# Stage 1 of a two-stage Toeplitz convolution: the later row half as three fp32r products of 128 columns in place of one native fp32 product

## The chip, the cores and the metric

The kernel runs on one core of one Trainium2 chip. The metric is the device time of one execution in microseconds (us); lower is better. Before the change it is 597.12 us, the median of 3 runs (597.02 to 597.23).

## The reference, cut to what matters

`x` has 4 images of 64 channels of 256 x 256 fp32. For each channel a separable two-dimensional filter `k[c] = hx[:, c] outer hy[:, c]` is applied as a linear (not circular) convolution by an FFT of size 512, cut back to 256 x 256, and `x * bias[c]` is added:

```python
k = jnp.einsum('ijk,imk->ijmk', hx, hy)[0]          # filters from two small sine networks
k_f = jnp.fft.rfft2(k, s=(fft_size, fft_size)) / fft_size
u_f = jnp.fft.rfft2(x.astype(jnp.float32), s=(fft_size, fft_size))
y = jnp.fft.irfft2(u_f * k_f, s=(fft_size, fft_size))[..., :L, :L]
out = y + x * bias[:, None, None]
```

## The kernel before, in words

As the filter is an outer product, the kernel works it out as two products with triangular Toeplitz matrices, one along the rows of an image (stage 1, into the PSUM tile `psz`) and one along its columns (stage 2, into `psy`). The Toeplitz matrices of a channel are read as shifted windows of the reversed filter from a small table in DRAM (`load_t`), so a channel has one 128 x 256 matrix per direction; its second half of 128 columns is also the matrix of the later half of the rows, because a later input row reaches only later outputs.

**Precision.** The products are to come out close to fp32. An operand is split into `hi` (rounded to fp32r) and `lo` (what is left, as fp32r), and three fp32r matmuls `hi*hi`, `hi*lo` and `lo*hi` stand for one. `product` (L222 to L226) does that for the earlier row half, with 256 moving columns (L223, L224, L225), and takes the later row half, with 128 moving columns, as one native fp32 matmul of unsplit data (L226). The trace records a native fp32 matmul as two weight loads and two matmuls.

**Work and order.** A "pair" is two images of one channel; there are 64 channels and so 128 pairs. The loop runs 16 iterations of 4 channels (8 pairs, `q` from 0 to 7). Stage 1 of a pair has 4 products (two images `a`, two column halves `jc`). Stage 2 depends on the channel's kind, `KINDS = "DTTT"`: for the first of each four channels (D, 32 pairs) it is 4 more calls of `product` (`stage2_data`, with `z_raw` for the native part); for the others (T, 96 pairs) it is 9 fp32r matmuls of 512 columns (`stage2_filter`, L261 to L263). Stage 1 of all 128 pairs is the same: 512 calls of `product`.

**Engines.** Each has an order written out by hand, one step per pair:

- TensorE (PE): stage 1 of pair q+1, then stage 2 of pair q. `psz`, `psy`, `x_hi`, `x_lo` and the `z` tiles have two slots, by the parity of the pair.
- ScalarE (ACT): for every second pair the split of the next channel's filter (L296, L297), then `x_hi` of pair q+2 (L302), then for each image of pair q+1 the copy of stage 1's result out of `psz` (L310 and L311, or L313).
- VectorE (DVE): the filter's `t_lo` (L385), `x_lo` of pair q+2 (L391), `z_lo` of pair q+1 (L400 or L404), then the output of pair q with the bias term (L417 or L421), which reads `psy`.
- SyncE (SP) issues all DMAs: the store of pair q, and the loads of x and of the next filters one iteration (8 pairs) ahead.

Before the loop the two sine networks are worked out on TensorE, ScalarE and VectorE, with matmuls on a tile of zeros between them (L204), and the filter table goes to DRAM and back; `x_hi` and `x_lo` of the first two pairs are made meanwhile.

```python
pe.matmul(ps, hi, t_hi[:, c, f, :], start=True, stop=False)
pe.matmul(ps, hi, t_lo[:, c, f, :], start=False, stop=False)
pe.matmul(ps, lo, t_hi[:, c, f, :], start=False, stop=False)
return pe.matmul(ps[:, 0:H], raw, t_raw[:, c, f, :], start=False, stop=True)
```

Of the kernel before, what the change touches and what calls it, by code (L numbers as in the profile page):

```python
# [8 lines left out]
F32 = mybir.dt.float32  # L9
F32R = mybir.dt.float32r  # L10
# [3 lines left out]
P = 128  # L14
H = P
# [32 lines left out]
def build_program(nc, x, xt, networks, bias, decay, out, E, ORDER, S):  # L48
# [8 lines left out]
    with ExitStack() as ctx:  # L57
        def sb(name, shape, dt=F32):
            return ctx.enter_context(nc.sbuf_tensor(name, shape, dt))
# [22 lines left out]
        x_raw = sb("x_raw", [P, PAIRS, 2, 2, S])  # L82
        x_side = sb("x_side", [P, 2 * len(TURNED), 2, 2, S])
        y_out = sb("y_out", [P, PAIRS, 2, 2, S])
        x_hi = sb("x_hi", [P, 2, 2, S], F32R)
        x_lo = sb("x_lo", [P, 2, 2, S], F32R)

        z_hi = sb("z_hi", [P, 2, 2, 2, S], F32R)
        z_lo = sb("z_lo", [P, 2, 2, 2, S], F32R)
# [110 lines left out]
        @block.tensor  # L200
        def _(pe):
            def warm_up(count):
                for _ in range(count):
                    pe.matmul(psy[:, 0, 0, :, :], idle[:, 0:P], idle[:, :], start=True, stop=True)  # L204

            pe.wait_ge(idle_ready, 1)
            warm_up(WARM_START)

            pe.wait_ge(nets_landed, 16)
            for l in range(LAYERS + 1):  # L210
                for h, t in enumerate(spans):
                    if l:
                        pe.wait_ge(mlp_sine, 2 * (l - 1) + h + 1)
                    for rows in halves:
                        k = slice(rows.start, rows.start + E) if l == 0 else rows
                        src = zt[k, t] if l == 0 else hidden[k, t]
                        mm = pe.matmul(layer_product(l, h)[rows, :], weights[l][k, :], src,  # L217
                                       start=True, stop=True)
                    mm.then_inc(mlp_product, 1)
                warm_up(WARM_LAYER[l])  # L220

            def product(ps, hi, lo, raw, c, f):  # L222
                pe.matmul(ps, hi, t_hi[:, c, f, :], start=True, stop=False)  # L223
                pe.matmul(ps, hi, t_lo[:, c, f, :], start=False, stop=False)  # L224
                pe.matmul(ps, lo, t_hi[:, c, f, :], start=False, stop=False)  # L225
                return pe.matmul(ps[:, 0:H], raw, t_raw[:, c, f, :], start=False, stop=True)  # L226

            def stage1(i, pair, first=False):
                q = pair % PAIRS
                s, c = q % 2, q // 2  # L230
                pe.wait_ge(x_split, PAIRS * i + pair + 1)
                if first:
                    pe.wait_ge(first_split, 1)
                elif q % 2 == 0:
                    pe.wait_ge(t_split, TURN * i + pair // 2 + 1)
                    pe.wait_ge(t_raw_done, TURN * i + pair // 2 + 1)
                for a in range(2):
                    for jc in range(2):
                        j = slice(jc * P, jc * P + P)
                        mm = product(psz[:, s, a, jc, :], x_hi[:, s, a, j], x_lo[:, s, a, j],  # L240
                                     x_raw[:, q, a, 1, j], c, 0)
                    mm.then_inc(z_product, 1)

            def stage2_data(i, q):
                s, c = q % 2, q // 2
                for a in range(2):
                    pe.wait_ge(z_lo_done, 2 * PAIRS * i + 2 * q + a + 1)
                    for ic in range(2):
                        r = slice(ic * P, ic * P + P)
                        mm = product(psy[:, s, a, ic, :], z_hi[:, s, 0, a, r], z_lo[:, s, 0, a, r],  # L250
                                     z_raw[:, s, a, r], c, 1)
                    mm.then_inc(y_product, 1)

            def stage2_filter(i, q):
                s, c = q % 2, q // 2
                far, near = slice(0, H), slice(H, S)
                pe.wait_ge(z_lo_done, 2 * PAIRS * i + 2 * q + 2)

                def terms(ps, taps, k, start, stop):
                    hi, lo = t_hi[:, c, 1, taps], t_lo[:, c, 1, taps]  # L260
                    pe.matmul(ps, hi, z_hi[:, s, k, :, :], start=start, stop=False)  # L261
                    pe.matmul(ps, lo, z_hi[:, s, k, :, :], start=False, stop=False)  # L262
                    return pe.matmul(ps, hi, z_lo[:, s, k, :, :], start=False, stop=stop)  # L263

                terms(psy[:, s, 0, :, :], near, 0, True, True).then_inc(y_product, 1)
                terms(psy[:, s, 1, :, :], far, 0, True, False)
                terms(psy[:, s, 1, :, :], near, 1, False, True).then_inc(y_product, 1)

            stage1(0, 0, first=True)
            pe.wait_ge(t_split, 1)  # L270
            pe.wait_ge(t_raw_done, 1)

            def iteration(i, last):
                for q in range(PAIRS):
                    if not last or q + 1 < PAIRS:
                        stage1(i, q + 1)
                    if KINDS[q // 2] == "D":
                        stage2_data(i, q)
                    else:
                        stage2_filter(i, q)  # L280

            with pe.Fori(0, ITERS - 1) as i:
                iteration(i, False)
            iteration(ITERS - 1, True)

        @block.scalar
        def _(act):
            for l in range(LAYERS):
                for h, t in enumerate(spans):
                    act.wait_ge(mlp_reduced, 2 * l + h + 1)  # L290
                    nc.scalar.activation(hidden[:, t], reduced[:, t], ACT.Sin).then_inc(mlp_sine, 1)

            def split_t(i, c):
                act.wait_ge(t_landed[c % TURN], 16 * (i + c // TURN + 1))
                k = c % TURN
                nc.scalar.copy(t_hi[:, k, :, :], t_stage[:, k, :, :]).then_inc(t_hi_done, 1)  # L296
                nc.scalar.copy(t_raw[:, k, :, :], t_stage[:, k, :, H:S]).then_inc(t_raw_done, 1)  # L297

            def split_x(i, pair):
                q = pair % PAIRS  # L300
                act.wait_ge(x_landed[q], 16 * (i + pair // PAIRS + 1))
                nc.scalar.copy(x_hi[:, q % 2, :, :], x_raw[:, q, :, 0, :]).then_inc(x_hi_done, 1)  # L302

            def evacuate(i, pair):
                q = pair % PAIRS
                s = q % 2
                for a in range(2):
                    act.wait_ge(z_product, 2 * PAIRS * i + 2 * pair + a + 1)
                    if KINDS[q // 2] == "D":
                        nc.scalar.copy(z_raw[:, s, a, :], backwards(psz[:, s, a, 1, :]))  # L310
                        nc.scalar.copy(z_hi[:, s, 0, a, :], backwards(psz[:, s, a, 0, :])).then_inc(z_hi_done, 1)  # L311
                    else:
                        nc.scalar.copy(z_hi[:, s, :, a, :], psz[:, s, a, :, :]).then_inc(z_hi_done, 1)  # L313

            split_x(0, 0)
            split_x(0, 1)
            act.wait_ge(t_first_landed, 16)
            nc.scalar.copy(t_hi[:, 0, 0, :], t_stage[:, 0, 0, :]).then_inc(first_hi, 1)
            nc.scalar.copy(t_raw[:, 0, 0, :], t_stage[:, 0, 0, H:S]).then_inc(first_hi, 1)
            act.wait_ge(t_landed[0], 16)  # L320
            nc.scalar.copy(t_hi[:, 0, 1, :], t_stage[:, 0, 1, :]).then_inc(t_hi_done, 1)
            nc.scalar.copy(t_raw[:, 0, 1, :], t_stage[:, 0, 1, H:S]).then_inc(t_raw_done, 1)
            evacuate(0, 0)

            def iteration(i, last):
                for q in range(PAIRS):
                    if q % 2 == 0 and not (last and q // 2 + 1 >= TURN):
                        split_t(i, q // 2 + 1)
                    if not last or q + 2 < PAIRS:
                        split_x(i, q + 2)  # L330
                    if not last or q + 1 < PAIRS:
                        evacuate(i, q + 1)

            with act.Fori(0, ITERS - 1) as i:
                iteration(i, False)
            iteration(ITERS - 1, True)

        @block.vector
        def _(dve):
# [48 lines left out]
            def split_x(i, pair):  # L388
                q = pair % PAIRS
                dve.wait_ge(x_hi_done, PAIRS * i + pair + 1)  # L390
                nc.vector.tensor_tensor(x_lo[:, q % 2, :, :], x_raw[:, q, :, 0, :],  # L391
                                        x_hi[:, q % 2, :, :].bitcast(F32), ALU.subtract).then_inc(x_split, 1)

            def split_z(i, pair):
                q = pair % PAIRS
# [106 lines left out]
```

## Time and profile before

| | |
|---|---|
| time before, median of 3 runs | 597.12 us (597.02 to 597.23) |
| the profiled execution's own time | 596.99 us |
| its span in the trace | 595.2 us |
| TensorE busy with matmuls | 588.4 us, 99% |
| TensorE's weight loads | 540.8 us, 91% |
| VectorE busy | 459.8 us, 77% |
| ScalarE busy | 276.4 us, 46% |
| DMA moved | 202.09 MB, mean 340 GB/s |
| granted TensorE clock, mean | 0.999 of full speed |

The span is the time from the first to the last recorded instruction; the execution's own time has 1.8 us more around it. Busy time is the union of an engine's records. Records of one engine can overlap where its work is pipelined: a matmul's record lasts until its last result has drained, so the time that one matmul takes of a stream is read from the starts of neighbours, not from the length of a record. Weight loads (PEld) run beside matmuls and have records of their own.

### The profile page before, as it was taken

The page shows a single profiled execution, that of the slowest core. Times are in us where ns is not written, and L with a number is a line of the kernel's source. Part 1 is how long each engine was busy: PE and PEld are TensorE (multiplying, and loading weights), DVE is VectorE, ACT ScalarE, POOL GpSimd, SP SyncE. Part 2 cuts the span into 40 slices and gives each one's busy share as a digit, 9 for nine tenths or more (in the row PEclk, how much of TensorE's full clock was granted, in tenths as well). Part 3 has the DMA queues.
Part 4 walks back from the last instruction along what each step waited for, and adds up shares of the span by engine and source line. Part 5 has one row for each costly group of instructions (what it writes and reads, how often), then busy time and mean ns, then how long its engine had stood idle before and what let it go on. Part 6 is the DMA issues. An engine that isn't in the chain of part 4 may idle for free.

```text
span 595.2 us, 12550 instructions
## 1 busy us (share of the span) xinstructions
PE 588.4 (99%) x4153; PEld 540.8 (91%) x4153; DVE 459.8 (77%) x745; ACT 276.4 (46%) x585; POOL 0.2 (0%) x4
## 2 busy tenths in 40 slices
PE   8999999999999999999999999999999999999997
PEld 3799999999999999999999999999999999999996
DVE  5487787877878787787877878787787877778785
ACT  2454454454454454454454454454454454454441
POOL 0000000000000000000000000000000000000000
PEclk9999999999999999999999999999999999999999
DMA  4899999999999999999999999999999999999933
GB/s 170 256 394 405 390 331 388 336 348 345 357 379 308 390 342 347 371 319 372 345 368 349 350 380 302 394 333 348 375 329 386 340 357 341 354 378 298 406 159 143
DMA packets 68697, 202.09 MB, mean 340 GB/s; under 512 B 6864, under 2 KB 23504, under 8 KB 68688
## 3 DMA queue, kind: packets, MB, share of 16 engines
q1 hardware_dynamic: 68688, 201.98, 94.4%
q8 instruction: 5, 0.08, 0.1%
q14 instruction: 4, 0.03, 0.0%
HBM read 134.65 MB, written 67.31 MB: 339 GB/s over the span
## 4 chain that ended last, share of the span: by engine, by line
PE 97%; DVE 1%; DMA 1%; ACT 0%; issue 0%; DVEq 0%
PE psz L226 19%; PE psy L261 11%; PE psy L263 11%; PE psy L262 11%; PE psz L223 10%; PE psz L225 10%; PE psz L224 10%; PE psy L226 5%; PE psy L223 3%; PE psy L225 3%; PE psy L224 3%; PE psy L204 1%; DMA t_stage<-filters_reversed 1%; PE psz L217 0%; DMA filters_reversed<-grow 0%; DVE angle L352 0%
## 5 line engine op out<-in xcount | busy, mean ns | idle before, releaser
L313 ACT CAST z_hi<-psz 128x512 fp32r<-128x512 f32 x192 | 112.7, 587 | 227.9 <-PE psz L226 227.9
L226 PE MATMUL psz<-t_raw,x_raw 128*128 128x128 f32 x1024 | 196.5, 273 | 0.0
L404 DVE TENSOR_TENSOR z_lo<-psz,z_hi 128x512 fp32r<-128x512 f32 x192 | 132.5, 690 | 62.4 <-ACT z_hi L313 62.4
L223 PE MATMUL psz<-t_hi,x_hi 128*128 128x256 f32 x512 | 178.3, 348 | 0.5 <-DVE t_lo L429 0.5
L226 PEld LDWEIGHTS psz<-t_raw,x_raw 128*128 128x128 f32 x1024 | 158.7, 191 | 0.0
L421 DVE SCALAR_TENSOR_TENSOR y_out<-x_side,bias_bc,psy 128x512 f32<-128x512 f32 x192 | 142.7, 743 | 14.3 <-PE psy L263 5.2
L225 PE MATMUL psz<-t_hi,x_lo 128*128 128x256 f32 x512 | 144.9, 283 | 0.0
L224 PE MATMUL psz<-t_lo,x_hi 128*128 128x256 f32 x512 | 144.1, 281 | 0.0
L261 PE MATMUL psy<-z_hi,t_hi 128*128 128x512 f32 x288 | 121.5, 422 | 0.0
L263 PE MATMUL psy<-z_lo,t_hi 128*128 128x512 f32 x288 | 113.1, 393 | 0.0
L262 PE MATMUL psy<-z_hi,t_lo 128*128 128x512 f32 x288 | 112.5, 391 | 0.0
L223 PEld LDWEIGHTS psz<-t_hi,x_hi 128*128 128x128 f32 x512 | 97.5, 190 | 4.6 <-issue 0.9
L224 PEld LDWEIGHTS psz<-t_lo,x_hi 128*128 128x128 f32 x512 | 97.9, 191 | 3.8
L225 PEld LDWEIGHTS psz<-t_hi,x_lo 128*128 128x128 f32 x512 | 96.1, 188 | 0.0
L391 DVE TENSOR_TENSOR x_lo<-x_raw,x_hi 128x512 fp32r<-128x512 f32 x128 | 87.6, 685 | 0.1
L302 ACT CAST x_hi<-x_raw 128x512 fp32r<-128x512 f32 x128 | 79.8, 624 | 0.0
L263 PEld LDWEIGHTS psy<-z_lo,t_hi 128*128 128x128 f32 x288 | 54.0, 188 | 12.8
L262 PEld LDWEIGHTS psy<-z_hi,t_lo 128*128 128x128 f32 x288 | 54.5, 189 | 8.5
L261 PEld LDWEIGHTS psy<-z_hi,t_hi 128*128 128x128 f32 x288 | 54.3, 189 | 8.2
L417 DVE SCALAR_TENSOR_TENSOR y_out<-x_raw,bias_bc,psy 128x512 f32<-128x512 f32 x64 | 47.8, 747 | 12.9 <-PE psy L226 12.7
L310 ACT COPY z_raw<-psz 128x256 f32<-128x256 f32 x64 | 23.9, 373 | 67.6 <-PE psz L226 67.6
L400 DVE TENSOR_TENSOR z_lo<-psz,z_hi 128x256 fp32r<-128x256 f32 x64 | 27.1, 424 | 31.4 <-ACT z_hi L311 31.3
(39 smaller groups left out, 454.0 us busy)
## 6 DMA issues: line engine op xcount, KB each, us to landing
x_raw<-x_dram SPq DMA_DIRECT2D x128, 512.0 KB, 6.9
out_dram<-y_out SPq DMA_DIRECT2D x128, 512.0 KB, 6.1
x_side<-x_turned_dram SPq DMA_DIRECT2D x96, 512.0 KB, 7.7
t_stage<-filters_reversed SPq DMA_DIRECT2D x63, 256.0 KB, 7.7
nets<-networks SPq DMA_DIRECT2D x1, 258.0 KB, 2.6
t_stage<-filters_reversed SPq DMA_DIRECT2D x2, 128.0 KB, 3.7
filters_reversed<-grow SPq DMA_DIRECT2D x1, 192.0 KB, 1.9
decay_sb<-decay SPq DMA_DIRECT2D x1, 128.0 KB, 2.4
```

Source lines behind the costliest of these rows:

```text
L223: pe.matmul(ps, hi, t_hi[:, c, f, :], start=True, stop=False)
L224: pe.matmul(ps, hi, t_lo[:, c, f, :], start=False, stop=False)
L225: pe.matmul(ps, lo, t_hi[:, c, f, :], start=False, stop=False)
L226: return pe.matmul(ps[:, 0:H], raw, t_raw[:, c, f, :], start=False, stop=True)
L261: pe.matmul(ps, hi, z_hi[:, s, k, :, :], start=start, stop=False)
L262: pe.matmul(ps, lo, z_hi[:, s, k, :, :], start=False, stop=False)
L263: return pe.matmul(ps, hi, z_lo[:, s, k, :, :], start=False, stop=stop)
L302: nc.scalar.copy(x_hi[:, q % 2, :, :], x_raw[:, q, :, 0, :]).then_inc(x_hi_done, 1)
L313: nc.scalar.copy(z_hi[:, s, :, a, :], psz[:, s, a, :, :]).then_inc(z_hi_done, 1)
L391: nc.vector.tensor_tensor(x_lo[:, q % 2, :, :], x_raw[:, q, :, 0, :], x_hi[:, q % 2, :, :].bitcast(F32), ALU.subtract).then_inc(x_split, 1)
L404: nc.vector.tensor_tensor(z_lo[:, s, :, a, :], psz[:, s, a, :, :], z_hi[:, s, :, a, :].bitcast(F32), ALU.subtract).then_inc(z_lo_done, 1)
L421: nc.vector.scalar_tensor_tensor(out=y_out[:, q, a, :, :], in0=x_side[:, side_slot(q), a, :, :], scalar=scale, in1=psy[:, s, a, :, :], op0 ...
```

## The change

`x_hi` and `x_lo` get room for both row halves, ScalarE and VectorE split both in one instruction each (1024 elements a partition where there were 512), and stage 1 calls a new `split_product` with six fp32r matmuls: the three of 256 columns as before, and three of 128 columns for the later row half. Stage 2 is left as it is. `t_raw` is still made for both directions.

```diff
-        x_hi = sb("x_hi", [P, 2, 2, S], F32R)
-        x_lo = sb("x_lo", [P, 2, 2, S], F32R)
+        x_hi = sb("x_hi", [P, 2, 2, 2, S], F32R)
+        x_lo = sb("x_lo", [P, 2, 2, 2, S], F32R)
...
+            def split_product(ps, hi, lo, c):
+
+                near = slice(0, H)
+                pe.matmul(ps, hi[0], t_hi[:, c, 0, :], start=True, stop=False)
+                pe.matmul(ps, hi[0], t_lo[:, c, 0, :], start=False, stop=False)
+                pe.matmul(ps, lo[0], t_hi[:, c, 0, :], start=False, stop=False)
+                pe.matmul(ps[:, near], hi[1], t_hi[:, c, 0, H:S], start=False, stop=False)
+                pe.matmul(ps[:, near], hi[1], t_lo[:, c, 0, H:S], start=False, stop=False)
+                return pe.matmul(ps[:, near], lo[1], t_hi[:, c, 0, H:S], start=False, stop=True)
...
-                        mm = product(psz[:, s, a, jc, :], x_hi[:, s, a, j], x_lo[:, s, a, j],
-                                     x_raw[:, q, a, 1, j], c, 0)
+                        mm = split_product(psz[:, s, a, jc, :], [x_hi[:, s, a, k, j] for k in range(2)],
+                                           [x_lo[:, s, a, k, j] for k in range(2)], c)
...
-                nc.scalar.copy(x_hi[:, q % 2, :, :], x_raw[:, q, :, 0, :]).then_inc(x_hi_done, 1)
+                nc.scalar.copy(x_hi[:, q % 2, :, :, :], x_raw[:, q, :, :, :]).then_inc(x_hi_done, 1)
...
-                nc.vector.tensor_tensor(x_lo[:, q % 2, :, :], x_raw[:, q, :, 0, :],
-                                        x_hi[:, q % 2, :, :].bitcast(F32), ALU.subtract).then_inc(x_split, 1)
+                nc.vector.tensor_tensor(x_lo[:, q % 2, :, :, :], x_raw[:, q, :, :, :],
+                                        x_hi[:, q % 2, :, :, :].bitcast(F32), ALU.subtract).then_inc(x_split, 1)
```

## Rows read from the trace of the kernel before

**Rows 1.** Page of the whole run: span, busy time by engine, granted clock by 40 slices

```profile
span 595.2 us, 12550 instructions
...
PE 588.4 (99%) x4153; PEld 540.8 (91%) x4153; DVE 459.8 (77%) x745; ACT 276.4 (46%) x585; POOL 0.2 (0%) x4
...
PEclk9999999999999999999999999999999999999999
```

**Rows 2.** Page, the chain that ended last, share of the span by engine, then by line

```profile
PE 97%; DVE 1%; DMA 1%; ACT 0%; issue 0%; DVEq 0%
PE psz L226 19%; PE psy L261 11%; PE psy L263 11%; PE psy L262 11%; PE psz L223 10%; PE psz L225 10%; PE psz L224 10%; PE psy L226 5%; PE psy L223 3%; PE psy L225 3%; PE psy L224 3%; PE psy L204 1%; DMA t_stage<-filters_reversed 1%; PE psz 
```

**Rows 3.** Longest wait, 24 to 590 us: who waited for whom, total, times, longest

```profile
ACT z_hi L313 <- PE psz L226: 227.9, 192, 2.6
```

**Rows 4.** Windows view, 40 to 580 us: length, then busy by PE, PEld, DVE, ACT, POOL

```profile
40.00:580.00 540.00, 540.00 (x3845) 504.75 (x3844) 427.80 (x668) 259.27 (x546) 0.00 (x0) 1.00 0.97 351
```

**Rows 5.** Timeline of the first 28 us: start us, us, engine, line, operation; PEld is the weight load

```profile
1.19 2.31 PE L204 MATMUL psy<-idle 128*128 128x512 bf16 x5 [1.19 <-DVE idle L340]
...
13.67 6.65 PE L204 MATMUL psy<-idle 128*128 128x512 bf16 x30
14.04 1.28 DVE L391 TENSOR_TENSOR x_lo<-x_raw,x_hi 128x512 fp32r<-128x512 f32 x2
...
20.73 0.19 PEld L223 LDWEIGHTS psz<-t_hi,x_hi 128*128 128x128 f32 x1 [0.92 <-issue]
20.77 0.36 PE L223 MATMUL psz<-t_hi,x_hi 128*128 128x256 f32 x1 [0.45 <-DVE t_lo L429]
...
20.84 0.19 PEld L224 LDWEIGHTS psz<-t_lo,x_hi 128*128 128x128 f32 x1
20.96 0.28 PE L224 MATMUL psz<-t_lo,x_hi 128*128 128x256 f32 x1
...
27.72 0.36 PE L223 MATMUL psz<-t_hi,x_hi 128*128 128x256 f32 x1
```

**Rows 6.** Timeline of TensorE alone: a stage 2, then the next pair's stage 1

```profile
301.77 0.48 PE L261 MATMUL psy<-z_hi,t_hi 128*128 128x512 f32 x1
...
302.55 0.40 PE L261 MATMUL psy<-z_hi,t_hi 128*128 128x512 f32 x1
...
303.24 0.39 PE L261 MATMUL psy<-z_hi,t_hi 128*128 128x512 f32 x1
...
303.93 0.28 PE L223 MATMUL psz<-t_hi,x_hi 128*128 128x256 f32 x1
...
304.28 0.39 PE L226 MATMUL psz<-t_raw,x_raw 128*128 128x128 f32 x2
...
306.16 0.48 PE L261 MATMUL psy<-z_hi,t_hi 128*128 128x512 f32 x1
```

**Rows 7.** Groups of weight loads by shape: count, busy us, mean ns of one

```profile
L226 PEld LDWEIGHTS psz<-t_raw,x_raw 128*128 128x128 f32 x1024 | 158.7, 191 | 0.0
...
L223 PEld LDWEIGHTS psz<-t_hi,x_hi 128*128 128x128 f32 x512 | 97.5, 190 | 4.6 <-issue 0.9
...
L204 PEld LDWEIGHTS psy<-idle 128*128 128x128 bf16 x57 | 5.6, 105 | 8.7 <-issue 2.8 <-DVE idle L340 1.2
```

**Rows 8.** Groups of VectorE by shape

```profile
L391 DVE TENSOR_TENSOR x_lo<-x_raw,x_hi 128x512 fp32r<-128x512 f32 x128 | 87.6, 685 | 0.1
...
L400 DVE TENSOR_TENSOR z_lo<-psz,z_hi 128x256 fp32r<-128x256 f32 x64 | 27.1, 424 | 31.4 <-ACT z_hi L311 31.3
```

**Rows 9.** Groups of ScalarE by shape

```profile
L302 ACT CAST x_hi<-x_raw 128x512 fp32r<-128x512 f32 x128 | 79.8, 624 | 0.0
...
L318 ACT CAST t_hi<-t_stage 128x256 fp32r<-128x256 f32 x1 | 0.4, 404 | 5.3 <-DMA t_stage<-filters_reversed 5.3
```

**Rows 10.** Timeline of VectorE in a steady pair

```profile
301.00 0.69 DVE L391 TENSOR_TENSOR x_lo<-x_raw,x_hi 128x512 fp32r<-128x512 f32 x1
...
302.67 0.69 DVE L404 TENSOR_TENSOR z_lo<-psz,z_hi 128x512 fp32r<-128x512 f32 x1 [0.39 <-ACT z_hi L313]
```

## The prediction

> **What bounds the kernel now.** I read the page's head first, to see which engine is full: TensorE is busy 588.4 of 595.2 us, VectorE 77%, ScalarE 46%, at full granted clock in all 40 slices [rows 1]. Then the chain of work that ended last: 97% of it is TensorE, and its largest line is the one that the change takes out of stage 1, L226 on `psz`, with 19% [rows 2]. Then the waits once the loop runs, to see whether TensorE ever starves: the longest in total is ScalarE waiting for TensorE, 227.9 us in 192 waits, and in the windows view TensorE is busy 540.00 of 540.00 us while VectorE has 427.80 and ScalarE 259.27 [rows 3, 4]. So the kernel's time is the sum of what TensorE's instructions take one after another. What counts is each one's step, from its start to the next one's.
>
> **Steps.** A matmul of 256 columns in fp32r: three from 303.93 to 304.28, 0.117 us each. One of 512 columns: three from 302.55 to 303.24, 0.230 us each [rows 6]. A whole `product` call: at the start of the loop the same line L223 starts at 20.77 and at 27.72, with 12 calls between (stage 1 of two pairs, stage 2 of a D pair), so 6.95 / 12 = 0.579 us [rows 5]. The native fp32 product thus takes 0.579 - 3 x 0.117 = 0.228 us. As a check, a T pair lasts from 301.77 to 306.16, 4.39 us, and 4 x 0.579 + 9 x 0.230 = 4.39 [rows 6].
>
> **The change on TensorE.** Taken out: 512 native products (128 pairs x 4), 512 x 0.228 = 117 us. Put in: 1536 matmuls of 128 columns, each with its own weight load of 128 columns. No row shows such a matmul, so its step is bounded. From below: its columns alone, half of the 256-column step, 0.059 us. From above: no row gives 128 columns a longer step than the native product's, 0.228 us. Between them stands the weight load. At 20.73 TensorE comes out of a wait and loads weights for L223 with no matmul running; the next load starts only at 20.84, when the first matmul starts (its record is 0.08 us longer than the others' 0.28, because it opened before its weights were there) [rows 5]. So a load of 128 fp32r columns keeps the loader for 0.11 us, and the next load does not start before the matmul ahead of it has. With 256 columns this is hidden: 0.117 us of matmul covers 0.11 us of load. With 128 columns 0.059 us of matmul covers half, and the load sets the step. I take 0.111 us, four parts of the load's 0.110 and one of the 0.117 at which loads follow each other beside fp32r matmuls. Three of them take 0.333 us where the native product took 0.228: plus 0.105 us a call, and 512 calls give **plus 53.8 us**.
>
> That the load of fp32r is no quicker than that of fp32 is in the groups of weight loads: 190 ns a record for L223 (fp32r), 191 for L226 (native), against 105 for the bf16 tile of zeros [rows 7].
>
> **The change on ScalarE and VectorE.** 128 `x_hi` casts go from 512 to 1024 elements. From 256 elements (404 ns) to 512 (624 ns) a cast grows by 220 ns [rows 9], so 1024 take about 1.06 us: 128 x 0.44 = 56 us more, on an engine with 280 idle us in the 540 us of the loop [rows 4]. The `x_lo` subtractions go from 0.685 us to 0.685 + 2 x (0.685 - 0.424) = 1.21 us [rows 8]: 128 x 0.52 = 67 us more. I cost both at nothing, because TensorE's work hides them. VectorE is busy 427.80 / 540 x 4.45 = 3.53 us of a mean pair of 4.45 us (three of 4.39, one of 8 x 0.579 = 4.63) [rows 4]; with 0.52 more it has 4.05 us in a pair that will last about 4.87. In order of time: `x_lo` made at 301.00 is ready at 301.69 and is first used by the stage 1 that starts at 303.93, 2.2 us later; 0.44 + 0.52 us fit. Behind it stands `z_lo`, of which the second is ready at 303.36 and used at 306.16, 2.8 us later [rows 6, 10]. If the cover were gone, TensorE would wait up to 0.5 us a pair, 64 us in all. Before the loop both `x_lo` are done by 15.32 and the first product starts at 20.77 [rows 5], so about 2.5 us more on ScalarE and VectorE cost nothing. No DMA is added or moved, and the 351 GB/s of the loop, at a DMA share of 0.97 [rows 4], are spread over a longer time. No wait is added. The end is stage 2 alone, as before.
>
> **Sum.** The profiled execution took 596.99 us (595.2 in its span and 1.8 around it), 0.13 us below the median. 596.99 + 53.8 = 650.8; against the median 597.12 + 53.8 = **651 us**.
>
> **Rivals.**
>
> *A. The loads hide, and it gets faster.* Place: the step between two 128-column matmuls. If the next load could start while the one ahead is still waiting for its matmul, or if fp32r loads were as short as the bf16 ones (85 ns shorter by their records), the columns would set the step: 3 x 0.059 = 0.176 us, minus 0.052 a call, minus 27 us: 570 us. VectorE would then have 4.05 us of a pair of 4.24 and still hold; the DMA would have to rise from 351 to 368 GB/s, which could take some of the gain. It decides below a step of 0.228 / 3 = 0.076 us. For it: nothing but that the trace never shows a load pressed by a short matmul of the full array. Against it: the 0.11 us from 20.73 to 20.84, and 190 ns against 105. If half of the load were hidden, the step would be 0.085 us and the time 611. Chance 0.09: 0.06 that it ends faster, 0.01 within the bound, 0.02 slower but short of my range.
>
> The Trainium skill (TensorE: Matmul & The Clock Gate, Back-to-back issue gap) tells of a sustained stream of load and matmul pairs with about 81 ns at 128 columns. By that figure three take 0.243 us, plus 0.015 a call, and the time would be 605 us by that page as an estimate. No run here shows it yet; the 0.11 us between the loads [rows 5] speaks against it for fp32r.
>
> *B. Short fp32r matmuls lose their speed.* Place: the same three instructions. If fp32r keeps its rate only for long moving operands, a 128-column one would cost what the native product costs, 0.228 us: plus 0.456 a call, plus 233 us: 830 us. For it: the smallest fp32r matmul in the trace has 256 columns [rows 6], so nothing excludes it. Against it: 256 and 512 columns have the same rate (0.117 and 0.230 us), with no sign of a penalty that grows as they get shorter. Chance 0.07.
>
> *C. The clock.* Stage 1's array would stream columns 0.117 x 3 + 0.059 x 3 = 0.53 of 0.68 us. Should the granted clock fall from 2.4 to 1.2 GHz, matmuls double: the first five bf16 matmuls took about 2.31 / 5 = 0.46 us each, thirty later ones 6.65 / 30 = 0.22 [rows 5]. The whole loop at that pace would pass 1000 us. Before, the engine never paused in the loop and the clock stood at full [rows 1, 4], and nothing will pause it. Chance 0.01.
>
> *D. The split becomes the bound.* VectorE needs 4.05 us of 4.87, so its subtraction would have to take 0.8 us more than I reckon. It would add up to 60 us more: 711. Chance 0.02.
>
> *E. The change does less than it says*: no, the two products have the same rows of the filter and of x, and stage 2's native products stay (L226 on `psy`, 5% of the chain [rows 2]).
>
> **The numbers.** My forecast has 0.81, and 651 us is its time. Its own ends: the timeline prints to 0.01 us, so the load may be 0.105, and the 256-column step 0.114, which makes the native product 0.237: 0.315 - 0.237 = 0.078 a call, plus 40 us, 637. At the other end the step beside a fp32r matmul may be 0.125: 0.375 - 0.228 = 0.147, plus 75 us, 672. This range, 637 to 672, holds nearly all of the 0.81 and so 8 in 10; A lies below it, B, C and D above, and are left out. What a measurement of this kernel can tell from no change is 0.2%, 1.2 us. Faster by more: 0.06 (A). Within: 0.01. Slower: 0.93.
>
> **What the profile after would show.** Right: loads of the three short matmuls 0.11 us apart, a call of 0.68 to 0.69 us, a T pair of 4.8, TensorE still without a wait in the loop, VectorE's share up by 67 us to about 527 us. Against it: short matmuls 0.06 us apart (A) or 0.23 (B), a granted clock under full (C), or TensorE waiting for `x_lo` (D). The forecast also falls, with the right step, if the 256-column steps behind a short matmul grow.

## The result: 650.77 us, 9.0% slower, and the profile after

The changed kernel takes 650.77 us, the median of 4 runs (650.49 to 651.03), against 597.13 us: a ratio of 1.0895, 95% interval 1.0882 to 1.0909. The prediction said 651 us, within 637 to 672.

The page of the kernel after, its head and its clock line:

```profile
span 648.7 us, 13573 instructions
...
PE 641.4 (99%) x4664; PEld 595.0 (92%) x4665; DVE 528.6 (81%) x745; ACT 331.4 (51%) x585; POOL 0.2 (0%) x4
...
PEclk9999999999999999999999999999999999999999
```

Against [rows 1], TensorE has grown from 588.4 to 641.4 us and is as full as before; VectorE has grown by 68.8 and ScalarE by 55.0 us, and neither has come near to being full. The clock is still full. The chain that ended last is again 97% TensorE, as in [rows 2], with L226's 19% on `psz` replaced by L234 (5%), L235 (9%) and L236 (9%):

```profile
PE 97%; DVE 1%; DMA 1%; ACT 0%; issue 0%; DVEq 0%
PE psz L231 12%; PE psy L271 11%; PE psy L272 10%; PE psy L273 10%; PE psz L233 9%; PE psz L232 9%; PE psz L235 9%; PE psz L236 9%; PE psz L234 5%; PE psy L226 4%; PE psy L223 3%; PE psy L224 2%; PE psy L225 2%; DMA t_stage<-filters_reverse
```

Waits from 24 to 645 us (two of seven lines), and busy time from 40 to 635 us (columns as in [rows 4]):

```profile
ACT z_hi L323 <- PE psz L236: 227.0, 192, 2.9
...
DVE x_lo L401 <- ACT x_hi L312: 0.6, 1, 0.6
```

```profile
40.00:635.00 595.00, 595.00 (x4363) 560.43 (x4363) 496.47 (x672) 313.39 (x549) 0.00 (x0) 1.00 0.94 318
```

As in [rows 3, 4], no wait of TensorE is in the list of waits and it is busy 595.00 of 595.00 us. The one new wait is VectorE's, 0.6 us, once. So the time went into TensorE's own steps. This is a call of `split_product` in the timeline (PEld is the weight load):

```profile
301.88 0.19 PEld L234 LDWEIGHTS psz<-t_hi,x_hi 128*128 128x128 f32 x1
301.99 0.22 PE L234 MATMUL psz<-t_hi,x_hi 128*128 128x128 f32 x1
301.99 0.19 PEld L235 LDWEIGHTS psz<-t_lo,x_hi 128*128 128x128 f32 x1
302.05 0.28 PE L235 MATMUL psz<-t_lo,x_hi 128*128 128x128 f32 x1
302.10 0.19 PEld L236 LDWEIGHTS psz<-t_hi,x_lo 128*128 128x128 f32 x1
302.16 0.27 PE L236 MATMUL psz<-t_hi,x_lo 128*128 128x128 f32 x1
302.21 0.19 PEld L231 LDWEIGHTS psz<-t_hi,x_hi 128*128 128x128 f32 x1
302.27 0.34 PE L231 MATMUL psz<-t_hi,x_hi 128*128 128x256 f32 x1
302.32 0.19 PEld L232 LDWEIGHTS psz<-t_lo,x_hi 128*128 128x128 f32 x1
...
302.96 0.34 PE L231 MATMUL psz<-t_hi,x_hi 128*128 128x256 f32 x1
```

Look at the starts of the loads: 301.88, 301.99, 302.10, 302.21, 302.32. Each is 0.11 us behind the one before, though a short matmul's columns take half of that: L235's record opens 0.06 us behind L234's. It opens before the matmul has its weights, so its length (0.28 against L234's 0.22) holds the wait; the next load, at 302.10, marks the true start. From 302.27 to 302.96 the call takes 0.69 us, where `product` took 0.579 [rows 5]. The first matmul of one stage 2 and of the next, in T pairs:

```profile
309.38 0.45 PE L271 MATMUL psy<-z_hi,t_hi 128*128 128x512 f32 x1
...
314.20 0.45 PE L271 MATMUL psy<-z_hi,t_hi 128*128 128x512 f32 x1
```

A T pair lasts 4.82 us, where it had 4.39 [rows 6]: 0.43 more, four calls of 0.105 and a little.

The wider splits, from the page's groups (busy us, mean ns):

```profile
L401 DVE TENSOR_TENSOR x_lo<-x_raw,x_hi 128x1024 fp32r<-128x1024 f32 x128 | 156.0, 1219 | 0.6 <-ACT x_hi L312 0.6
...
L312 ACT CAST x_hi<-x_raw 128x1024 fp32r<-128x1024 f32 x128 | 134.6, 1053 | 0.0
```

### The profile page after: what moved, and what is told of

Read it like the earlier page. It is cut to its first block, busy times and chain, and to the rows that moved or that the text cites. A ratio compares the mean times of both kernels' runs of the same rounds, so it can differ in the third digit from the quotient of the medians.

```text
span 648.7 us, 13573 instructions
## 1 busy us (share of the span) xinstructions
PE 641.4 (99%) x4664; PEld 595.0 (92%) x4665; DVE 528.6 (81%) x745; ACT 331.4 (51%) x585; POOL 0.2 (0%) x4
## 4 chain that ended last, share of the span: by engine, by line
PE 97%; DVE 1%; DMA 1%; ACT 0%; issue 0%; DVEq 0%
PE psz L231 12%; PE psy L271 11%; PE psy L272 10%; PE psy L273 10%; PE psz L233 9%; PE psz L232 9%; PE psz L235 9%; PE psz L236 9%; PE psz L234 5%; PE psy L226 4%; PE psy L223 3%; PE psy L224 2%; PE psy L225 2%; DMA t_stage<-filters_reversed 1%; PE psy L204 0%; DVE angle L362 0%
## 5 line engine op out<-in xcount | busy, mean ns | idle before, releaser
L231 PE MATMUL psz<-t_hi,x_hi 128*128 128x256 f32 x512 | 166.3, 325 | 0.5 <-DVE t_lo L439 0.5
L401 DVE TENSOR_TENSOR x_lo<-x_raw,x_hi 128x1024 fp32r<-128x1024 f32 x128 | 156.0, 1219 | 0.6 <-ACT x_hi L312 0.6
L235 PE MATMUL psz<-t_lo,x_hi 128*128 128x128 f32 x512 | 141.1, 276 | 0.0
L236 PE MATMUL psz<-t_hi,x_lo 128*128 128x128 f32 x512 | 139.8, 273 | 0.0
L312 ACT CAST x_hi<-x_raw 128x1024 fp32r<-128x1024 f32 x128 | 134.6, 1053 | 0.0
L271 PE MATMUL psy<-z_hi,t_hi 128*128 128x512 f32 x288 | 118.2, 410 | 0.0
L234 PE MATMUL psz<-t_hi,x_hi 128*128 128x128 f32 x512 | 113.5, 222 | 0.0
L231 PEld LDWEIGHTS psz<-t_hi,x_hi 128*128 128x128 f32 x512 | 97.9, 191 | 4.6 <-issue 0.9
L232 PEld LDWEIGHTS psz<-t_lo,x_hi 128*128 128x128 f32 x512 | 97.9, 191 | 3.7
L236 PEld LDWEIGHTS psz<-t_hi,x_lo 128*128 128x128 f32 x512 | 98.0, 191 | 0.0
L234 PEld LDWEIGHTS psz<-t_hi,x_hi 128*128 128x128 f32 x512 | 96.6, 189 | 0.0
L235 PEld LDWEIGHTS psz<-t_lo,x_hi 128*128 128x128 f32 x512 | 96.5, 189 | 0.0
L233 PEld LDWEIGHTS psz<-t_hi,x_lo 128*128 128x128 f32 x512 | 96.3, 188 | 0.0
```

What stands on the lines that cost most here:

```text
L231: pe.matmul(ps, hi[0], t_hi[:, c, 0, :], start=True, stop=False)
L232: pe.matmul(ps, hi[0], t_lo[:, c, 0, :], start=False, stop=False)
L233: pe.matmul(ps, lo[0], t_hi[:, c, 0, :], start=False, stop=False)
L234: pe.matmul(ps[:, near], hi[1], t_hi[:, c, 0, H:S], start=False, stop=False)
L235: pe.matmul(ps[:, near], hi[1], t_lo[:, c, 0, H:S], start=False, stop=False)
L236: return pe.matmul(ps[:, near], lo[1], t_hi[:, c, 0, H:S], start=False, stop=True)
```

## The experiments

**Split and matmuls apart.** The first two runs each make one half of the change. In `e1_split_alone` stage 1 calls the old product on the wider tiles:

```diff
-                        mm = split_product(psz[:, s, a, jc, :], [x_hi[:, s, a, k, j] for k in range(2)],
-                                           [x_lo[:, s, a, k, j] for k in range(2)], c)
+                        mm = product(psz[:, s, a, jc, :], x_hi[:, s, a, 0, j], x_lo[:, s, a, 0, j],
+                                     x_raw[:, q, a, 1, j], c, 0)
```

> ScalarE and VectorE split both row halves (1024 elements), but stage 1 still takes the native fp32 product for the later half; the later half of x_hi and x_lo is made and not read. My theory (the splits are hidden, TensorE pays everything): 597.1 us, within 0.2%. The rival that the wider splits have a share in the slowdown: above 598.3 us, up to 661 if none of the 64 us of VectorE were hidden.

Measured: 597.34 us, ratio 1.0001 (0.9991 to 1.0011). Busy time from 40 to 580 us:

```profile
40.00:580.00 540.00, 540.00 (x3844) 504.76 (x3844) 482.85 (x667) 311.69 (x547) 0.00 (x0) 1.00 0.98 351
```

VectorE's 427.80 us of [rows 4] have become 482.85 and TensorE is still busy for all 540.00. The splits cost nothing.

In `e2_matmuls_alone` the six matmuls stand as in the change, on a split of the earlier half alone; the later half's part of the result is left out:

```diff
-                        mm = split_product(psz[:, s, a, jc, :], [x_hi[:, s, a, k, j] for k in range(2)],
-                                           [x_lo[:, s, a, k, j] for k in range(2)], c)
+                        mm = split_product(psz[:, s, a, jc, :], [x_hi[:, s, a, 0, j] for k in range(2)],
+                                           [x_lo[:, s, a, 0, j] for k in range(2)], c)
...
-                nc.scalar.copy(x_hi[:, q % 2, :, :, :], x_raw[:, q, :, :, :]).then_inc(x_hi_done, 1)
+                nc.scalar.copy(x_hi[:, q % 2, :, 0, :], x_raw[:, q, :, 0, :]).then_inc(x_hi_done, 1)
...
-                nc.vector.tensor_tensor(x_lo[:, q % 2, :, :, :], x_raw[:, q, :, :, :],
+                nc.vector.tensor_tensor(x_lo[:, q % 2, :, 0, :], x_raw[:, q, :, 0, :],
```

> The six matmuls of the change, but only the earlier row half of x is split, as before, and the three short matmuls read it in place of the later half: the later half's contribution is left out and the earlier half's comes in twice. My theory: 650.8 us within 0.2%, all of the slowdown. The rival that the wider splits take part of it: under 649.5 us.

Measured: 650.78 us, ratio 1.0891 (1.0873 to 1.0909), the whole slowdown.

**Columns or weights.** The next two halve the one and the other side of the short matmuls, and leave out the part of the result that this costs. `e3_moving_64` takes the moving side:

```diff
-                pe.matmul(ps[:, near], hi[1], t_hi[:, c, 0, H:S], start=False, stop=False)
+                pe.matmul(ps[:, 0:64], hi[1], t_hi[:, c, 0, H:H + 64], start=False, stop=False)
```

and so for the other two.

> The three short matmuls stream 64 moving columns in place of 128; the other 64 columns of the later row half's product are left out. The theory that the weight load (128 columns) sets their step: the step stays 0.11 us and the time 650.8 us, at most 1 us less. The rival that a step follows the moving columns (0.059 us for 128 and a constant): each step loses 0.028 us, 1536 of them 43 us, and the time is 608 us.

Measured: 650.91 us, ratio 1.0893 (1.0875 to 1.0911): half of the short matmuls' columns gone, nothing gained. Its loads in the timeline:

```profile
302.93 0.19 PEld L234 LDWEIGHTS psz<-t_hi,x_hi 128*128 128x128 f32 x1
303.05 0.19 PE L234 MATMUL psz<-t_hi,x_hi 128*128 128x64 f32 x1
303.05 0.19 PEld L235 LDWEIGHTS psz<-t_lo,x_hi 128*128 128x128 f32 x1
...
303.16 0.19 PEld L236 LDWEIGHTS psz<-t_hi,x_lo 128*128 128x128 f32 x1
...
303.27 0.19 PEld L231 LDWEIGHTS psz<-t_hi,x_hi 128*128 128x128 f32 x1
```

L235's and L236's loads and the next call's start 0.11 us apart, as with 128 columns. `e4_weights_64` takes the stationary side, with the last long matmul behind the short ones:

```diff
+                pe.matmul(ps[0:64, near], hi[1][:, 0:64], t_hi[:, c, 0, H:S], start=False, stop=False)
+                pe.matmul(ps[0:64, near], hi[1][:, 0:64], t_lo[:, c, 0, H:S], start=False, stop=False)
+                pe.matmul(ps[0:64, near], lo[1][:, 0:64], t_hi[:, c, 0, H:S], start=False, stop=False)
+                return pe.matmul(ps, lo[0], t_hi[:, c, 0, :], start=False, stop=True)
```

> The three short matmuls have 64 stationary columns in place of 128 (half of the output rows of the later half's product are left out); they stand before the last of the three long ones. If the load sets the step and a load of 64 columns takes half of 0.11 us, two of the three short steps fall to 0.059 us (their 128 moving columns), and the third still has the load of a long matmul's 128 weight columns behind it, 0.109: 0.10 us less a call, 51 us in all, 600 us. The rival that the short step has another cause (a fixed cost of a matmul or of its issue): 650.8 us.

Measured: 597.29 us, ratio 1.0003 (0.9993 to 1.0012), 53.5 us less than the changed kernel and 2.7 below what I expected. Stage 1 came out as expected, 51.7 us shorter; the rest was gained in stage 2, which the edit does not touch (table in the next section). That the time equals that of the kernel before is chance. Its loads:

```profile
300.46 0.14 PEld L233 LDWEIGHTS psz<-t_hi,x_hi 128*64 128x64 f32 x1
...
300.58 0.14 PEld L234 LDWEIGHTS psz<-t_lo,x_hi 128*64 128x64 f32 x1
...
300.64 0.14 PEld L235 LDWEIGHTS psz<-t_hi,x_lo 128*64 128x64 f32 x1
...
300.70 0.19 PEld L236 LDWEIGHTS psz<-t_hi,x_lo 128*128 128x128 f32 x1
...
300.81 0.19 PEld L231 LDWEIGHTS psz<-t_hi,x_hi 128*128 128x128 f32 x1
```

The loads of 64 columns start 0.06 us apart, at the pace of 128 moving columns, and only L236, the long one with 128 weight columns, has 0.11 us again before the next load may start (300.70 to 300.81). The same number of matmuls and of moving columns, half of the weights in three of the six: the price is the load. The Trainium skill (TensorE: Matmul & The Clock Gate, LDWEIGHTS) gives a load as its columns divided by 1.2 GHz; that makes, as an estimate, 107 ns for 128 columns and 53 for 64. The 0.11 us here agree for the first; the second is hidden here beside a matmul of 0.06 us.

**One ahead, or running on?** Six loads of 0.109 us would be 0.654 us, less than the 0.686 us of a call. `e5_interleaved` puts a long matmul beside each short one:

```diff
                 pe.matmul(ps, hi[0], t_hi[:, c, 0, :], start=True, stop=False)
+                pe.matmul(ps[:, near], hi[1], t_hi[:, c, 0, H:S], start=False, stop=False)
                 pe.matmul(ps, hi[0], t_lo[:, c, 0, :], start=False, stop=False)
+                pe.matmul(ps[:, near], hi[1], t_lo[:, c, 0, H:S], start=False, stop=False)
                 pe.matmul(ps, lo[0], t_hi[:, c, 0, :], start=False, stop=False)
-                pe.matmul(ps[:, near], hi[1], t_hi[:, c, 0, H:S], start=False, stop=False)
-                pe.matmul(ps[:, near], hi[1], t_lo[:, c, 0, H:S], start=False, stop=False)
                 return pe.matmul(ps[:, near], lo[1], t_hi[:, c, 0, H:S], start=False, stop=True)
```

> The same six matmuls, in the order long, short, long, short, long, short. My theory (the loader is one ahead: the next load starts when a matmul starts, so a step is the longer of this matmul's columns and the next load): three steps of 0.117 and three of 0.109 us in any order, 650.8 us. The rival that the loader runs on beside long matmuls and only a row of short ones empties it: six loads of 0.109 us set a call, 0.654 in place of 0.686 us, 16 us less, 634 us.

Measured: 657.05 us, ratio 1.0988 (1.0968 to 1.1007): neither. The loader does not run on, so the rival is out by 23 us, but my 650.8 missed by 6 us too. Its loads:

```profile
300.52 0.19 PEld L232 LDWEIGHTS psz<-t_hi,x_hi 128*128 128x128 f32 x1
...
300.65 0.19 PEld L233 LDWEIGHTS psz<-t_lo,x_hi 128*128 128x128 f32 x1
...
300.76 0.19 PEld L234 LDWEIGHTS psz<-t_lo,x_hi 128*128 128x128 f32 x1
...
300.88 0.19 PEld L235 LDWEIGHTS psz<-t_hi,x_lo 128*128 128x128 f32 x1
...
300.99 0.19 PEld L236 LDWEIGHTS psz<-t_hi,x_lo 128*128 128x128 f32 x1
...
301.11 0.19 PEld L231 LDWEIGHTS psz<-t_hi,x_hi 128*128 128x128 f32 x1
...
301.22 0.19 PEld L232 LDWEIGHTS psz<-t_hi,x_hi 128*128 128x128 f32 x1
```

From one to the next: 0.13, 0.11, 0.12, 0.11, 0.12, 0.11. The short steps are as before and the long ones 0.12 to 0.13 us. Of the 6.3 us above the changed kernel, stage 1 has 3.5 (2.772 us a pair against 2.744, same table), 2.3 ns for each long matmul; 2.3 us more are in stage 2, whose instructions are the same. Why either grew is not settled.

**The price of one short matmul.** `e6_two_short` drops the third:

```diff
-                pe.matmul(ps[:, near], hi[1], t_lo[:, c, 0, H:S], start=False, stop=False)
-                return pe.matmul(ps[:, near], lo[1], t_hi[:, c, 0, H:S], start=False, stop=True)
+                return pe.matmul(ps[:, near], hi[1], t_lo[:, c, 0, H:S], start=False, stop=True)
```

> The third short matmul, lo*hi of the later half, is left out. My theory: one step of 0.109 us less a call, 56 us, so 595.0 us: two short fp32r matmuls cost what the one native fp32 product costs, within 2.5 us of the kernel before. A rival in which the short matmuls' price is the switch between long and short (once a call) and not a step each: 650.8 less 0.057 us x 512, 622 us.

Measured: 598.84 us, ratio 1.0018 (1.0008 to 1.0028). By the ratios the removed step is worth (1.0895 - 1.0018) x 597.1 / 512 = 0.102 us, not 0.109; the time is 3.8 us above my 595.0 and far from the rival's 622. In stage 1 itself a pair fell from 2.744 to 2.318 us, 0.107 us a call; 2.3 us of the miss lie in stage 2 (same table). Two short fp32r matmuls cost within 0.3% of the whole what the native product costs, so the change is slower by its third.

`e8_moving_256` doubles the moving side instead:

```diff
-                pe.matmul(ps[:, near], hi[1], t_hi[:, c, 0, H:S], start=False, stop=False)
+                pe.matmul(ps, hi[1], t_hi[:, c, 0, :], start=False, stop=False)
```

and so for the other two.

> The three short matmuls stream all 256 moving columns (the later half's product is added to outputs where it doesn't belong). If the load sets their step of 0.109 us, twice the columns cost only what 256 columns take beyond it, 0.117 - 0.109 = 0.008 us each: 12 us, 663 us. If columns set it, three times 0.058 us a call are added, 89 us: 740 us.

Measured: 667.42 us, ratio 1.1163 (1.1143 to 1.1183): 16.7 us for 196,608 more columns, 4 us above my 663. From 64 to 128 columns a step costs nothing more, from 128 to 256 it costs 16.7 / 1536 = 0.011 us: the load's floor lies just under what 256 columns take. That step was 0.008 us in my sum, as I took a long one for 0.117 us; here it is 0.12 (2.873 us a pair, 24 steps).

**Weights that load faster.** If the load is the price, cross products in bf16 should be cheap, since a bf16 load's record is 105 ns against 190 [rows 7]. `e7_bf16_cross` makes the four cross products of stage 1 in bf16 (and `t_raw`, which stage 1 no longer reads, for stage 2 alone); of the edit against the changed kernel, the lines that matter here:

```diff
                 pe.matmul(ps, hi[0], t_hi[:, c, 0, :], start=True, stop=False)
-                pe.matmul(ps, hi[0], t_lo[:, c, 0, :], start=False, stop=False)
-                pe.matmul(ps, lo[0], t_hi[:, c, 0, :], start=False, stop=False)
+                pe.matmul(ps, hb[0], t_lb[:, c, :], start=False, stop=False)
+                pe.matmul(ps, lb[0], t_hb[:, c, :], start=False, stop=False)
                 pe.matmul(ps[:, near], hi[1], t_hi[:, c, 0, H:S], start=False, stop=False)
-                pe.matmul(ps[:, near], hi[1], t_lo[:, c, 0, H:S], start=False, stop=False)
-                return pe.matmul(ps[:, near], lo[1], t_hi[:, c, 0, H:S], start=False, stop=True)
+                pe.matmul(ps[:, near], hb[1], t_lb[:, c, H:S], start=False, stop=False)
+                return pe.matmul(ps[:, near], lb[1], t_hb[:, c, H:S], start=False, stop=True)
...
+                nc.scalar.copy(x_hb[:, q % 2, :, :, :], x_raw[:, q, :, :, :]).then_inc(x_hb_done, 1)
...
+                nc.scalar.copy(t_hb[:, k, :], t_stage[:, k, 0, :])
```

> The hi*hi products stay fp32r; the four cross products of stage 1 (long and short) take bf16 operands: x_lo and t_lo are written as bf16, and ScalarE makes bf16 copies of x and of the filter; stage 2 is unchanged. Order: long hi*hi, two long cross, short hi*hi, two short cross. Theory: a bf16 load is too short to set a step, so only the two steps with an fp32r load behind a matmul stay at 0.109 us: 0.117 + 0.109 + 0.109 + 0.057 + 0.056 + 0.109 = 0.557 us a call against 0.686, 66 us less: 585 us. Rival one, that bf16 loads keep the loader as long as fp32r ones: about 648 us. Rival two, that ScalarE (3.9 us of a pair of 4.3) or its order now makes TensorE wait: 595 to 610 us.

Measured: 605.69 us, ratio 1.0128 (1.011 to 1.0146). That is 21 us above the theory. It falls into rival two's range, but not for rival two's reason: no wait of TensorE for another engine is in its trace. The timeline of one call shows what it is:

```profile
201.21 0.19 PEld L236 LDWEIGHTS psz<-t_hi,x_hi 128*128 128x128 f32 x1
...
201.43 0.10 PEld L237 LDWEIGHTS psz<-t_lb,x_hb 128*128 128x128 bf16 x1
201.44 0.28 PE L237 MATMUL psz<-t_lb,x_hb 128*128 128x256 bf16 x1
...
201.56 0.27 PE L238 MATMUL psz<-t_hb,x_lb 128*128 128x256 bf16 x1
...
201.73 0.10 PEld L240 LDWEIGHTS psz<-t_lb,x_hb 128*128 128x128 bf16 x1
201.73 0.23 PE L240 MATMUL psz<-t_lb,x_hb 128*128 128x128 bf16 x1
...
201.80 0.22 PE L241 MATMUL psz<-t_hb,x_lb 128*128 128x128 bf16 x1
201.80 0.19 PEld L236 LDWEIGHTS psz<-t_hi,x_hi 128*128 128x128 f32 x1
```

The fp32r load of L236 starts at 201.21 and takes 0.11 us, so its matmul runs from about 201.32 to 201.43, and only then does the bf16 load of L237 start. It is so in every call of the trace: L237's load is never less than 0.226 us behind L236's, about 0.11 of load and 0.117 of matmul. L237's matmul opens 0.01 us later and lasts until 201.56, 0.12 us where 256 bf16 columns take 0.11 (in the next run's rows, 304.03 to 304.14). After the short fp32r matmul the same again: load at 201.73, next matmul at 201.80, 0.07 us where short bf16 steps further down a row take 0.055. So each change from fp32r to bf16 costs some 0.015 to 0.02 us, and there are two a call. The half-covered load I had in my sum: L236's at 201.21 stands behind a bf16 matmul of 128 columns, and that step takes the load's 0.11 us. A call lasts 0.59 us (201.21 to 201.80), where I had summed 0.557.

The cure is the order: both fp32r loads behind a long matmul, one change of type. `e9_bf16_regrouped` moves two lines of the run before:

```diff
                 pe.matmul(ps, hi[0], t_hi[:, c, 0, :], start=True, stop=False)
-                pe.matmul(ps, hb[0], t_lb[:, c, :], start=False, stop=False)
-                pe.matmul(ps, lb[0], t_hb[:, c, :], start=False, stop=False)
                 pe.matmul(ps[:, near], hi[1], t_hi[:, c, 0, H:S], start=False, stop=False)
                 pe.matmul(ps[:, near], hb[1], t_lb[:, c, H:S], start=False, stop=False)
-                return pe.matmul(ps[:, near], lb[1], t_hb[:, c, H:S], start=False, stop=True)
+                pe.matmul(ps[:, near], lb[1], t_hb[:, c, H:S], start=False, stop=False)
+                pe.matmul(ps, hb[0], t_lb[:, c, :], start=False, stop=False)
+                return pe.matmul(ps, lb[0], t_hb[:, c, :], start=False, stop=True)
```

> The same six matmuls as in the run with bf16 cross products, in another order: long hi*hi and short hi*hi (fp32r) first, then the two short and the two long cross products (bf16). Theory: both fp32r loads of 0.111 us now stand behind a matmul of 256 columns, and the fp32r to bf16 change, behind which no bf16 load was started early, comes once a call and not twice. Steps 0.121 + 0.058 + 0.066 + 0.055 + 0.108 + 0.111 = 0.52 us where that run has 0.593: 0.07 us x 512, 36 us less than its 605.7, 570 us, faster than the kernel before. Rival one, that the order makes no difference because all loads add up: 606 us. Rival two, that VectorE (523 us busy) becomes the bound at places and TensorE waits for it: 572 to 585 us, with waits of TensorE in the trace.

Measured: 568.84 us, ratio 0.9522 (0.9509 to 0.9535): 4.8% faster than the kernel before, and 82 us faster than the change. One call, and the loop's windows:

```profile
303.62 0.19 PEld L236 LDWEIGHTS psz<-t_hi,x_hi 128*128 128x128 f32 x1
...
303.73 0.19 PEld L237 LDWEIGHTS psz<-t_hi,x_hi 128*128 128x128 f32 x1
...
303.90 0.10 PEld L238 LDWEIGHTS psz<-t_lb,x_hb 128*128 128x128 bf16 x1
...
303.92 0.10 PEld L239 LDWEIGHTS psz<-t_hb,x_lb 128*128 128x128 bf16 x1
...
303.98 0.10 PEld L240 LDWEIGHTS psz<-t_lb,x_hb 128*128 128x128 bf16 x1
...
304.03 0.10 PEld L241 LDWEIGHTS psz<-t_hb,x_lb 128*128 128x128 bf16 x1
...
304.14 0.19 PEld L236 LDWEIGHTS psz<-t_hi,x_hi 128*128 128x128 f32 x1
```

```profile
40.00:540.00 500.00, 500.00 (x4226) 460.52 (x4225) 468.25 (x710) 420.45 (x712) 0.00 (x0) 1.00 1.01 375
```

From 303.62 to 304.14 a call takes 0.52 us, as expected. The fp32r load of L237 stands behind L236's 256 columns and the next call's L236 behind L241's, both hidden; the bf16 loads at 303.92, 303.98 and 304.03 follow at the pace of the columns, 0.055 us. (The long bf16 matmuls take 0.11 us where fp32r ones took 0.117 to 0.12; that is the smaller part of the gain.) TensorE is busy for 500.00 of 500.00 us, with VectorE at 468.25 and the DMA share at 1.01, so this version is near two other bounds. It buys its speed with coarser cross products: bf16 copies of x and of the filter stand in them.

## Why the prediction was right, step by step, and where its parts were off

**The bound.** TensorE has no wait in the loop before or after. Its records overlap (L234's, from 301.99, lasts to 302.21, and L235's opens at 302.05), so neither busy time nor the list of waits would show a pause shorter than 0.1 us. What settles it is the two halves of the change, run apart: 597.34 and 650.78 us. All of the 53.6 us is in TensorE's instructions.

**The term.** I forecast 0.105 us more a call and 53.8 us; measured is 53.64 / 512 = 0.105. I took 0.111 us for a short step from the load that starts alone at 20.73 [rows 5]. The loads after are 0.11 us apart. That the load and not another cause sets it was argued ahead and is shown by `e3_moving_64` and `e4_weights_64`.

The sum is closer than its parts. Here is what a stage takes in each run, the mean in us over the trace from 30 us on, from the true start of its first matmul (the start of the load after it) to that of the next stage's (stages with a missing record left out):

| | stage 1 (128 pairs) | stage 2, T (96 pairs) | stage 2, D (32 pairs) |
|---|---|---|---|
| before | 2.316 | 2.079 | 2.323 |
| after | 2.744 | 2.070 | 2.307 |
| `e3_moving_64` | 2.757 | 2.050 | 2.321 |
| `e4_weights_64` | 2.340 | 2.049 | 2.317 |
| `e5_interleaved` | 2.772 | 2.089 | 2.322 |
| `e6_two_short` | 2.318 | 2.091 | 2.316 |
| `e8_moving_256` | 2.873 | 2.068 | 2.323 |

Stage 1 grew by 0.428 us a pair, 0.107 a call and 54.9 us in all; stage 2, whose instructions are the same, became 1.4 us shorter. I had 53.8 us for stage 1 and nothing for stage 2. Within the call two sizes were off as well. The native product is not 0.228 us but 0.22, as its rows in the kernel before show:

```profile
300.48 0.38 PE L226 MATMUL psz<-t_raw,x_raw 128*128 128x128 f32 x2
...
300.59 0.19 PEld L223 LDWEIGHTS psz<-t_hi,x_hi 128*128 128x128 f32 x1
...
300.70 0.19 PEld L224 LDWEIGHTS psz<-t_lo,x_hi 128*128 128x128 f32 x1
```

Its first matmul starts at 300.48, its second at 300.59 (with the next load), and the next call's L223 at 300.70. The three long steps take 0.36 us a call, before as after (302.32 to 302.68 after), and not the 0.351 that I took from three that follow a stage 2 [rows 6]; as the native product was what they left of 0.579, their error went into it. A hit to 0.2 us is therefore partly luck: stage 2 as a whole differs by up to 4 us between these runs for a reason that no run settles, and the range of 637 to 672 is what the method gives.

**The cover.** VectorE was forecast at about 527 us and has 528.6, with 1.219 us an `x_lo` against my 1.21; ScalarE's cast takes 1.053 against 1.06. `e1_split_alone` shows them hidden to 0.1%.

**The rivals.** A (loads hide, 570 or 611 us) is excluded by the load starts and by `e3_moving_64`. The Trainium skill's 81 ns for a load and matmul pair at 128 columns (TensorE: Matmul & The Clock Gate, Back-to-back issue gap) would have made, as an estimate, 605 us. The fp32r pairs here take 0.11 us and the bf16 pairs of `e9_bf16_regrouped` 0.055, and these measurements decide. B (short fp32r matmuls at the native product's 0.228 us) is excluded too: the short steps are 0.11 us, and two short matmuls cost what the native product does. C and D did not come: the granted clock stayed at its full level (2.4 GHz) and VectorE's only new wait is 0.6 us. C's price took the five bf16 matmuls of 0.46 us at the start [rows 5] for ones at the lower clock; the clock line shows the full level in that slice too [rows 1], so that this is what made them slow is not shown.

**What I left out.** The native product was counted as one lump. It is itself two loads and two matmul records, each with a step of 0.11 us in the rows above, as long as one load of 128 columns. Three loads in its place cannot be as quick. Whether the load or the streaming of the data sets the native step, no run here tells.

## What to carry to other kernels

For a stream of matmuls take, for each, the longer of its own columns and the next one's weight load; in this kernel 128 fp32r weight columns cost 0.11 us, nearly what 256 moving columns take, so below that width fewer columns gain nothing and the number of matmuls is the price. To see it in a trace, read the starts of the loads, not the lengths of the records, and look for a place where a load ran with nothing ahead of it. Where small terms allow bf16, put their matmuls next to each other, short ones first behind the fp32r ones and long ones last, so that the next fp32r load is covered.

## What the runs showed of the hardware that was not expected

A bf16 weight load was not started beside an fp32r matmul: it began when that matmul's columns ended (201.43 in `e7_bf16_cross`), with its matmul 0.01 us behind, and each such change cost some 0.015 to 0.02 us more than a step without it. The other way round, an fp32r load started with the bf16 matmul ahead of it (304.14 in `e9_bf16_regrouped`). The order of the same six instructions was worth 605.69 - 568.84 = 36.9 us. Beside each other, bf16 loads of 128 columns kept up with matmuls of 128 columns at 0.055 us a step. The Trainium skill (TensorE: Matmul & The Clock Gate, Weight-path perf modes) tells of a fast weight load that is on for 128 weights of a type other than FP32; the 0.055 us agree with that for bf16. fp32r loads look like those of native fp32 and not like it: 0.11 us, with records of 190 ns against 191 [rows 7].
